# Second attention: two of eight heads masked by an integer product on GpSimd, links and additive mask made by ScalarE

## Chip, cores and metric

The kernel runs on one core of a Trainium2 chip. The metric is the device time of one execution in microseconds (us); a kernel's time is the median of several runs. TensorE is called PE in the profile, VectorE DVE, ScalarE ACT, GpSimd POOL, SyncE SP.

## What is computed

64 graphs of 256 nodes with 256 features pass through two layers. Layer 0 is attention with a feed-forward net, layer 1 a masked attention whose part around the change is:

```python
q, k, v = heads(features @ Wq), heads(features @ Wk), heads(features @ Wv)   # 8 heads of 32
e = jnp.einsum('whqd,whkd->whqk', q, k)
e = jnp.where(e >= 0, e, ALPHA * e)
attn = jax.nn.softmax(jnp.where(adj[:, None] > 0, e, NEG), axis=-1)
h = jnp.einsum('whqk,whkd->whqd', attn, v)
out = _layernorm(h, g1, b1)
out = jnp.concatenate([out, features], axis=-1) @ Wffn.T
out = _layernorm(out, g2, b2) + features
```

A node attends only to its links (adj > 0); a node without a link attends to all nodes alike.

## The kernel before

Three parts follow each other and overlap at their ends: the first attention, the feed-forward net and `attention_second`, which the change edits. A second copy of the last two parts, built with a tag, stands in a branch that is taken only for other kinds of edges.

The second attention is a software pipeline over the 64 graphs. Each engine runs the same sequence of slots, eight (`H`) to a graph. The table `AT` says in which slot after a graph's start each stage runs; stage s of a graph runs in slot `AT[s]`, so it stands in slot number `AT[s] % 8` of some turn, and eight slots later the next graph's follows. Within a slot an engine takes its stages in the order in which they stand in its function, and waits in that order; nothing is reordered when the kernel runs. In one slot, therefore, stages of up to seven graphs stand side by side. "head_due" stages (S, max, ST, relu, add, exp) run in every slot, for one head each.

For a graph: the adjacency, and its transpose, are loaded (slot 4). VectorE makes `linked` (1 where the transposed adjacency is over 0, line 2149) and `mask` (NEG where the adjacency is 0, line 2155), both in slots with number 7. TensorE counts the links of each column (2284), VectorE makes `any_link` of it (2085), and GpSimd `far` = any_link − linked (2010): 1 for a pair without a link, 0 for a node with no link at all. The scores S of a head (2204) give on VectorE, with `mask` added, the largest linked score of each row (max, 2108). Two small VectorE steps per graph turn these into offsets (2116 and 2121, slot number 0), which TensorE transposes (2277, slot 1) and VectorE splits into rows (2093, 2095); SP stores and reloads them. The transposed scores of a head are made in a PSUM bank, one of two (ST, 2193); ScalarE applies a Relu in place (1902); the stage "add" adds to the same bank first `far` times a diagonal matrix with a large negative value (the far-matmul, 2179) and then the linear part and the offset (2182); ScalarE takes the exponential into `prob` (1896). The same bank is used again two heads later.

GpSimd adds the two halves of `prob` of two heads (`half_sum`, 2000, in slots 7, 1, 3 and 5), TensorE multiplies `prob` with the values (2300) and sums `half_sum` (2310). Then: the heads are turned back (2251), VectorE scales them (2131, slot 3) and takes the norm's statistics (2038 to 2049, slot 4), GpSimd makes the root and the shift (1984, 1986), ScalarE z1 (1921, slot 5), TensorE turns it (2259, slot 6), ScalarE and VectorE split it into two halves (1928, 2055), TensorE multiplies with the output weights (2164 to 2166, slots 7 and 0), VectorE makes y of it (2067, slot 1) and its statistics (slot 2), GpSimd root and shift, ScalarE z (1937, slot 4), GpSimd the affine part in three passes (2017, 2021, 2024, slot 5), and SP stores the result.

The order of VectorE's stages in its function is: hl, q_lo and k_lo (2061), y, xl (2072), rinv (2077), any, max_rows, max, offset, hs, stats0, zero_q (2142), linked, mask, stats1. GpSimd's: halved, the two roots, far, affine. ScalarE's: exp, relu, evac (1907), evac_sums (1914), z1, hh, z, the copies of q and k (1947), xh (1954), v_out (1962).

Of the kernel before, what the change touches and what calls it, by code (L numbers as in the profile page):

```python
# [6 lines left out]
ALU = mybir.AluOpType  # L7
# [7 lines left out]
P = 128  # L15
# [1603 lines left out]
def attention_second(nc, ctx, x_in, x_out, adj, adj_t, scr, scr_m, ident, late, banks, first_rows, old, finished, before, tag):  # L1619
# [12 lines left out]

    AT = {"load": 4, "load_adj": 4, "xT": 8, "xh": 8, "xl": 9, "q": 10, "q_hi": 10, "q_lo": 11, "linked": 7, "k": 12, "k_hi": 12, "k_lo": 13,
          "count": 9, "any": 9, "v": 14, "v_out": 14, "zero_q": 12, "far": 10, "store_qk": 13, "mask": 15, "S": 17, "max": 17,
          "offset": 24, "turn_max": 25, "max_rows": 26, "store_m": 26, "ST": 28, "relu": 28, "add": 29, "exp": 29, "halved": 31, "sums0": 37, "sums1": 39, "values": 33, "res": 45,
          "evac": 40, "evac_sums": 39, "turn_sum": 40, "rinv": 41, "turn_heads": 43, "hs": 43, "stats0": 44, "z1": 45, "turn_z": 46, "hh": 46, "hl": 47,
          "out_x": 47, "out": 48, "y": 49, "stats1": 50, "z": 52, "affine": 53, "store": 55}
    STEPS_TAIL = AT["store"] // H
# [27 lines left out]
    if True:  # L1666
# [48 lines left out]
        linked = sb("linked", [P, 2, NT, N], F16)  # L1715
        any_link = sb("any_link", [P, 2, N], F16)
        far = sb("far", [P, RING, NT, N], BF16)
        junk = sb("junk", [P, 2, NT, N], BF16)
        neg_max = sb("neg_max", [P, 2, MROWS], F32)
        neg_some = sb("neg_some", [P, 2, MROWS], F32)  # L1720
# [17 lines left out]
        shift = [sb(f"shift{i}", [P, NT], F32) for i in range(2)]  # L1738
        nw = [norm_scratch(ctx, nc, f"{L}nw{i}", NT) for i in range(2)]
        touch = sb("touch", [P, 4, 1], F32)  # L1740

        score = [banks[f"score{i}"][:].rearrange("p (t n) -> p t n", t=NT) for i in range(2)]
        score_t = [banks[f"pair{i}"][:].rearrange("p (t n) -> p t n", t=NT) for i in range(2)]
# [23 lines left out]
        counted = sem("counted")  # L1767
        any_ready = sem("any_ready")
        far_ready = sem("far_ready")
        mask_ready = again("mask_ready")  # L1770
        scores_done = sem("scores_done")
        max_done = sem("max_done")
# [32 lines left out]
        ROOTS = 2  # L1805
        AFF = 3
        LOADS = 6 * 16
        def column(h, it):

            return (h % HQ) * DC * NT + (h // HQ) * NT + it  # L1810
# [73 lines left out]
        def scalar(act):  # L1884
            def slot(t, h):
                if True:
# [69 lines left out]
                    if bp := due(t, h, "v_out"):  # L1956
                        act.wait_ge(proj_done, past["proj_done"] + count(bp, 4, 4))
                        if number(bp) == EARLY:
                            wait_old(act, "low_done")
                        if (n := after(back(bp, RING), HALVES, HALVES)) is not None:  # L1960
                            act.wait_ge(values_done, n)
                        nc.scalar.activation(values[bp[1] % RING].rearrange("p t n -> p (t n)"), proj[:], ACT.Copy).then_inc(v_ready, 1)

            return slot

        def gpsimd(pool):
            def first_constants(n):
                pool.wait_ge(finished["roots"][0], 2 * (n - 1))
                wait_old(pool, "row_out", "split")
                nc.gpsimd.memset(first_rows[KQ:P, :, 1], SHIFT).then_inc(stack_set, 1)  # L1970
                pool.wait_ge(stack_set, 1)
                pool.wait_ge(prep, 1)

            def late_constants():
                wait_old(pool, "down_done", "roots")
                nc.gpsimd.memset(late_rows[KQ:P, :, 1], SHIFT).then_inc(stack_set, 1)
                pool.wait_ge(stack_set, 2)

            def root(b, k, used):
                s = nw[k]  # L1980
                pool.wait_ge(seed_chain[k], count(b, SEEDS, SEEDS))
                if (n := after(back(b, 1), 1, 1)) is not None:
                    pool.wait_ge(used, n)
                nc.gpsimd.tensor_tensor(s["root"][:], s["var"][:], minus_halves[:], ALU.pow).then_inc(root_chain[k], 1)  # L1984
                pool.wait_ge(root_chain[k], count(b, ROOTS, 1))
                nc.gpsimd.tensor_tensor(shift[k][:], s["neg_mean"][:], s["root"][:], ALU.mult).then_inc(root_chain[k], 1)

            def slot(t, h):
                if True:
                    if number(t) == LATE and h == 0:  # L1990
                        late_constants()
                    if half := half_due(t, h, "halved"):
                        bv, k = half
                        pool.wait_ge(exp_done, past["exp_done"] + count(bv, H, 2 * k + 2))
                        if number(bv) == 0 and k == 0:
                            wait_old(pool, "y_ready")
                        if k % 2 == 0 and (n := after(back(bv, 1), 2, k // 2 + 1)) is not None:
                            pool.wait_ge(sums_done, n)
                        pair = prob[:, 2 * k:2 * k + 2]
                        nc.gpsimd.tensor_tensor(half_sum[:, 2 * k:2 * k + 2], pair[:, :, 0:N], pair[:, :, N:2 * N], ALU.add).then_inc(half_done, 1)  # L2000
                    if bg := due(t, h, "stats0"):
                        root(bg, 0, z1_ready)
                    if bg := due(t, h, "stats1"):
                        root(bg, 1, z_ready)
                    if ba := due(t, h, "far"):
                        i = ba[1] % 2
                        pool.wait_ge(any_ready, count(ba, 1, 1))
                        if (n := after(back(ba, RING), H, H)) is not None:
                            pool.wait_ge(added, n)
                        nc.gpsimd.tensor_tensor(far[:, ba[1] % RING], any_link[:, i].unsqueeze(1).to_broadcast([P, NT, N]), linked[:, i],  # L2010
                                                ALU.subtract).then_inc(far_ready, 1)
                    if bz := due(t, h, "affine"):
                        i = bz[1] % 2
                        pool.wait_ge(z_ready, count(bz, 1, 1))
                        if number(bz) == 0:
                            wait_old(pool, "out_stored0", "out_stored1")
                        nc.gpsimd.tensor_tensor(z[:, i], z[:, i], vrow[:, 0:1].to_broadcast([P, NT, D]), ALU.mult).then_inc(affine, 1)
                        pool.wait_ge(affine, count(bz, AFF, 1))
                        if exists(back(bz, 2)):
                            pool.wait_ge(out_stored[i], past["out_stored"] + uses(back(bz, 2), 2) * 16)  # L2020
                        nc.gpsimd.tensor_tensor(z_out[:, i], z[:, i], vrow[:, 1:2].to_broadcast([P, NT, D]), ALU.add).then_inc(affine, 1)
                        pool.wait_ge(affine, count(bz, AFF, 2))
                        pool.wait_ge(res_loaded[i], past["res_loaded"] + uses(bz, 2) * 16)
                        nc.gpsimd.tensor_tensor(z_out[:, i], z_out[:, i], res[:, i], ALU.add).then_inc(affine, 1)

            return slot, first_constants

        def vector(dve):
            def first_constants(n):
                nc.vector.memset(minus_halves[:], -0.5)  # L2030
                nc.vector.memset(offset[:], 0.0).then_inc(prep, 1)
                dve.wait_ge(prep, 1)

# [17 lines left out]
            def slot(t, h):  # L2051
                if True:
# [84 lines left out]
                    if bp := due(t, h, "zero_q"):  # L2137
# [3 lines left out]
                        parts = qk[:, i, 0:2].rearrange("p k (c n) -> p (k c) n", c=DC)  # L2141
                        nc.vector.tensor_tensor(parts, parts, any_link[:, i].unsqueeze(1).to_broadcast([P, 2 * DC, N]),
                                                ALU.mult).then_inc(q_zeroed, 1)
                    if ba := due(t, h, "linked"):
                        i = ba[1] % 2
                        dve.wait_ge(adjt_loaded[i], uses(ba, 2) * 16)
                        if (n := after(back(ba, 2), 1, 1)) is not None:
                            dve.wait_ge(far_ready, n)
                        nc.vector.tensor_scalar(linked[:, i], adjt_sb[:, i], 0.0, None, ALU.is_gt).then_inc(linked_ready, 1)
                    if ba := due(t, h, "mask"):  # L2150
                        i = ba[1] % 2
                        dve.wait_ge(adj_loaded[i], past["adj_loaded"] + uses(ba, 2) * 16)
                        if (n := after(back(ba, 2), H, H)) is not None:
# [7 lines left out]
        def tensor(pe):  # L2161
# [6 lines left out]
            def slot(t, h):  # L2168
                if True:
                    if one := head_due(t, h, "add"):  # L2170
# [5 lines left out]
                        if he == 0:  # L2176
                            pe.wait_ge(max_loaded[r4], past["max_loaded"] + uses(be, RING) * 16)
                            pe.wait_ge(far_ready, count(be, 1, 1))
                        nc.tensor.matmul(score_t[s].rearrange("p t n -> p (t n)"), far_ident[:], far[:, r4].rearrange("p t n -> p (t n)"),  # L2179
                                         start=False, stop=False, skip_group_check=True)  # L2180
                        for jt in range(NT):
                            last = nc.tensor.matmul(score_t[s][:, jt], stack[r4][0:KS, 1, a, c * N + jt * P:c * N + (jt + 1) * P],  # L2182
                                                    stack[r4][0:KS, 0, a, c * N:(c + 1) * N], start=False, stop=True, skip_group_check=True)
# [102 lines left out]
                    if half := half_due(t, h, "values"):  # L2286
                        bv, k = half
                        c, jt = k // 2, k % 2
                        r4 = bv[1] % RING
                        pe.wait_ge(exp_done, past["exp_done"] + count(bv, H, HQ * (c + 1)))  # L2290
                        if k == 0:
                            pe.wait_ge(v_ready, past["v_ready"] + count(bv, 1, 1))
                            if number(bv) == 0:
                                wait_old(pe, "y_ready")
                            if (n := after(back(bv, 1), 1, 1)) is not None:
                                pe.wait_ge(heads_out, past["heads_out"] + n)
# [501 lines left out]
```

## Time and profile before

| | us |
|---|---|
| median of 3 runs (1 core) | 3117.26 |
| lowest, highest | 3116.36, 3118.22 |
| profiled execution: time | 3120.98 |
| profiled execution: span, first to last instruction | 3117.4 |
| busy in the span: PE, DVE, ACT, POOL | 3014.1, 2487.2, 1998.1, 1673.0 |

The span is what the trace covers; the rest of the execution's time lies around it. Busy times are sums over an engine's instructions where overlaps count once; a matmul's end is modelled, so a TensorE that is busy all the time is not one at its peak. A timeline row gives an instruction's start in the span, its length, its line and its tiles; neighbouring instructions of a kind are merged into one row with their count. Tiles that share memory with earlier parts go by the earlier name: `prob` is f_gh, `half_sum` f_xb, the score banks bank_pairs (transposed) and bank_score.

### The profile page before, as it was taken

What the parts mean: (1) busy time and instruction counts of PE and PEld (TensorE: products, weight loads), DVE (VectorE), ACT (ScalarE), POOL (GpSimd) and SP (SyncE); (2) the same over time, 40 slices, a digit from 0 to 9 for tenths busy, and PEclk for the clock granted to TensorE, in tenths of its full rate; (3) what the DMA queues carried; (4) which work ended last, traced back from release to release, by engine and by line L of the source; (5) the groups of instructions that cost most, each with busy time, mean ns of one, the idle gap of its engine ahead of it and who ended that gap; (6) DMA issues with size and microseconds to landing.
All of it is one profiled execution on the core that took longest, in us unless ns stands there. A gap on an engine that the chain in (4) does not pass through costs nothing.

```text
span 3117.4 us, 75377 instructions
## 1 busy us (share of the span) xinstructions
PE 3014.1 (97%) x27909; PEld 2052.1 (66%) x27909; DVE 2487.2 (80%) x6763; ACT 1998.1 (64%) x3703; POOL 1673.0 (54%) x1512
## 2 busy tenths in 40 slices
PE   7999999999999989999999999999999999999994
PEld 4666666666666656666666667777777777777773
DVE  5888888888888876666666668888888888888882
ACT  4666665666666555666666657777777777777773
POOL 2555555555555553434344444666666666666664
PEclk9999999999999999999999999999999999999997
DMA  5445444444444432332323234444444444444430
GB/s 165 139 137 154 131 139 132 144 134 140 138 131 141 133 113 80 68 82 75 82 68 82 68 122 131 140 144 141 139 142 143 142 141 137 137 137 137 143 124 30
DMA packets 360385, 382.56 MB, mean 123 GB/s; under 512 B 101312, under 2 KB 268864, under 8 KB 360000
## 3 DMA queue, kind: packets, MB, share of 16 engines
q1 hardware_dynamic: 358848, 376.04, 39.4%
q8 instruction: 226, 3.70, 0.5%
q10 hardware_dynamic: 1152, 1.52, 0.2%
q14 instruction: 159, 1.30, 0.1%
HBM read 242.16 MB, written 118.49 MB: 116 GB/s over the span
## 4 chain that ended last, share of the span: by engine, by line
PE 74%; POOL 8%; DVE 7%; issue 7%; ACT 2%; DMA 1%; SPq 0%; POOLq 0%; DVEq 0%; ACTq 0%
PE bank_down L2300 4%; PE bank_pairs L2179 4%; PE bank_score L1581 4%; PE bank_down L2583 3%; PE bank_down L2585 3%; PE bank_down L2584 3%; PE bank_pairs L2583 3%; PE bank_pairs L2584 3%; PE bank_pairs L2182 3%; PE bank_pairs L2585 3%; PE bank_score L2204 3%; PE bank_pairs L2193 3%; PE bank_proj L2164 3%; PE bank_proj L2166 3%; PE bank_proj L2165 3%
## 5 line engine op out<-in xcount | busy, mean ns | idle before, releaser
L2533 DVE TENSOR_TENSOR f_gl<-f_act,f_gh 128x512 f16<-128x512 f32 x256 | 283.5, 1108 | 227.2 <-ACT f_act L2451 226.9
L1896 ACT ACTIVATE f_gh<-bank_pairs 128x512 f32<-128x512 f32 x512 | 304.2, 594 | 242.4 <-PE bank_pairs L2182 242.2
L2108 DVE CUSTOM_DVE_ANT_0 b_junk<-bank_score,b_mask 128x256 bf16<-128x256 f32 x1024 | 390.4, 419 | 38.9 <-issue 38.2
L1414 DVE TENSOR_TENSOR a_linked<-a_prob,a_mask 128x1024 f32<-128x1024 f32 x256 | 356.8, 1394 | 3.6 <-ACT a_prob L1209 3.6
L2000 POOL TENSOR_TENSOR f_xb<-f_gh 128x512 f32<-128x512 f32 x256 | 335.8, 1312 | 32.8 <-ACT f_gh L1896 32.5
L2446 ACT ACTIVATE f_gh<-bank_pairs,s_f_b 128x512 f16<-128x512 f32 x256 | 175.4, 685 | 247.5 <-PE bank_pairs L2585 247.5
L1984 POOL TENSOR_TENSOR b_nw_root<-b_nw_var,b_minus_halves 128x2 f32<-128x2 f32 x128 | 112.6, 880 | 402.3 <-DVE b_nw_neg_mean L2049 402.3
L1209 ACT ACTIVATE a_prob<-bank_down 128x1024 f32<-128x1024 f32 x256 | 259.4, 1013 | 107.2 <-PE bank_down L1495 102.1
L1407 DVE TENSOR_REDUCE a_neg_max<-bank_pairs 128x4 f32<-128x1024 f32 x256 | 307.3, 1201 | 0.8 <-PE bank_pairs L1508 0.8
L1902 ACT ACTIVATE bank_pairs<-bank_pairs 128x512 f32<-128x512 f32 x512 | 305.5, 597 | 0.0
L2583 PE MATMUL bank_down<-s_w,f_gh 128*128 128x256 f16 x1024 | 279.1, 273 | 0.8 <-DVE f_gl L2533 0.8
L2585 PE MATMUL bank_down<-s_w,f_gl 128*128 128x256 f16 x1024 | 279.1, 273 | 0.0
L2584 PE MATMUL bank_down<-s_w,f_gh 128*128 128x256 f16 x1024 | 279.1, 273 | 0.0
L1459 DVE SCALAR_TENSOR_TENSOR a_qk<-bank_proj,a_vcol,a_qk 128x256 f16<-128x256 f32 x256 | 112.2, 479 | 132.4 <-ACT a_qk L1221 132.4
L2179 PE MATMUL bank_pairs<-b_far,far_ident 128*128 128x512 bf16 x512 | 196.3, 383 | 8.4 <-ACT bank_pairs L1902 7.5
L2583 PE MATMUL bank_pairs<-f_x_parts,s_w 128*128 128x512 f16 x512 | 194.5, 380 | 0.0
L2584 PE MATMUL bank_pairs<-f_x_parts,s_w 128*128 128x512 f16 x512 | 194.4, 380 | 0.0
L2585 PE MATMUL bank_pairs<-f_x_parts,s_w 128*128 128x512 f16 x512 | 194.3, 380 | 0.0
L1322 POOL TENSOR_TENSOR a_xl<-a_x_sb,a_xh 128x512 f16<-128x512 f32 x64 | 75.3, 1176 | 205.3 <-ACT a_xh L1239 199.6
L2490 POOL TENSOR_TENSOR f_z<-f_z,s_f_vrow 128x1024 f32<-128x1024 f32 x32 | 75.8, 2368 | 189.4 <-ACT f_z L2466 189.4
L2451 ACT ACTIVATE f_act<-bank_pairs,s_f_b 128x512 f32<-128x512 f32 x256 | 174.1, 680 | 0.0
L1317 POOL TENSOR_TENSOR a_max_rows<-a_max,a_max_rows 16x128 f16<-16x128 f32 x64 | 27.9, 435 | 249.1 <-ACT a_max_rows L1249 249.1
(280 smaller groups left out, 9392.8 us busy)
## 6 DMA issues: line engine op xcount, KB each, us to landing
qk_scratch<-a_qk SPq DMA_DIRECT2D x128, 256.0 KB, 2.2
qk_scratch<-b_qk SPq DMA_DIRECT2D x128, 256.0 KB, 2.3
a_stack_a<-qk_scratch SPq DMA_DIRECT2D x192, 128.0 KB, 2.7
a_stack_b<-qk_scratch SPq DMA_DIRECT2D x192, 128.0 KB, 2.7
first_rows<-qk_scratch SPq DMA_DIRECT2D x192, 128.0 KB, 2.7
f_gl<-qk_scratch SPq DMA_DIRECT2D x192, 128.0 KB, 2.7
a_x_sb<-x_t SPq DMA_DIRECT2D x64, 256.0 KB, 2.8
a_adj_sb<-adj_t SPq DMA_DIRECT2D x64, 256.0 KB, 2.9
```

The lines of the kernel that those rows point to most:

```text
L1209: nc.scalar.activation(prob[:, k].rearrange("p e n -> p (e n)"), score_t[:].rearrange("p e t n -> p (e t n)"), ACT.Exp).then_inc(exp_done, 1)
L1407: nc.vector.tensor_reduce(neg_max[:, i, 0:MROWS].rearrange("p (a c t) -> p c a t", a=HQ, c=DC)[:, c, a0:a0 + 2], score[:], AX_X, ALU.max, ...
L1414: nc.vector.tensor_tensor(linked[:, k], prob[:, k], mask[:, be[1] % 2].unsqueeze(1).to_broadcast([P, 2, NT * N]), ALU.mult).then_inc(link_ ...
L1896: nc.scalar.activation(prob[:, he], score_t[s].rearrange("p t n -> p (t n)"), ACT.Exp, scale=ALPHA).then_inc(exp_done, 1)
L1902: nc.scalar.activation(score_t[s], score_t[s], ACT.Relu, scale=SLOPE - 1.0).then_inc(relu_done, 1)
L2000: nc.gpsimd.tensor_tensor(half_sum[:, 2 * k:2 * k + 2], pair[:, :, 0:N], pair[:, :, N:2 * N], ALU.add).then_inc(half_done, 1)
L2108: last = nc.vector.tensor_tensor_reduce(junk[:, s, it], score[s][:, it], mask[:, i, it], -1.0, 3e38, ALU.add, ALU.min, neg_max[:, i, col:c ...
L2179: nc.tensor.matmul(score_t[s].rearrange("p t n -> p (t n)"), far_ident[:], far[:, r4].rearrange("p t n -> p (t n)"), start=False, stop=Fal ...
L2533: nc.vector.tensor_tensor(gl[:, bu[1] % 2, f], act32[:, f % 2], gh[:, bu[1] % 2, f], ALU.subtract).then_inc(low_done, 1)
L2583: nc.tensor.matmul(out, lhs_h, rhs_h, start=start, stop=False)
L2584: nc.tensor.matmul(out, lhs_h, rhs_l, start=False, stop=False)
L2585: return nc.tensor.matmul(out, lhs_l, rhs_h, start=False, stop=stop)
```

## The change

The exponentials of heads 0 and 4 (`KEPT`) are no longer masked ahead of the exponential: their far-matmul is left out, and GpSimd multiplies the bits of the exponentials, read as int32, in place with `keep` (1 or 0, int32), made on VectorE from `far` as 1 − far. The stage "keep" stands in slot 3 (27), "kept" in slots 6 (head 0, 30) and 2 (head 4, 34), ahead of the other stages of GpSimd. The sums of halves of the pairs with a masked head, and the values, wait for the product too. `linked` and `mask` are made by ScalarE at the end of its slot 7, with Sign and with Identity (scale −NEG, bias NEG); only the tagged copy keeps them on VectorE.

```diff
--- before.py
+++ after.py
@@ -1632,7 +1632,7 @@
 
     AT = {"load": 4, "load_adj": 4, "xT": 8, "xh": 8, "xl": 9, "q": 10, "q_hi": 10, "q_lo": 11, "linked": 7, "k": 12, "k_hi": 12, "k_lo": 13,
           "count": 9, "any": 9, "v": 14, "v_out": 14, "zero_q": 12, "far": 10, "store_qk": 13, "mask": 15, "S": 17, "max": 17,
-          ..., "add": 29, "exp": 29, "halved": 31, ...
+          ..., "add": 29, "exp": 29, "keep": 27, "kept": 30, "halved": 31, ...
           "evac": 40, "evac_sums": 39, "turn_sum": 40, "rinv": 41, "turn_heads": 43, "hs": 43, "stats0": 44, "z1": 45, "turn_z": 46, "hh": 46, "hl": 47,
           "out_x": 47, "out": 48, "y": 49, "stats1": 50, "z": 52, "affine": 53, "store": 55}
     STEPS_TAIL = AT["store"] // H
@@ -1715,6 +1715,7 @@
         linked = sb("linked", [P, 2, NT, N], F16)
         any_link = sb("any_link", [P, 2, N], F16)
         far = sb("far", [P, RING, NT, N], BF16)
+        keep = sb("keep", [P, 2, NT * N], I32)
         junk = sb("junk", [P, 2, NT, N], BF16)
         neg_max = sb("neg_max", [P, 2, MROWS], F32)
         neg_some = sb("neg_some", [P, 2, MROWS], F32)
@@ -1738,6 +1739,7 @@
         shift = [sb(f"shift{i}", [P, NT], F32) for i in range(2)]
         nw = [norm_scratch(ctx, nc, f"{L}nw{i}", NT) for i in range(2)]
         touch = sb("touch", [P, 4, 1], F32)
+        neg_column = sb("neg_column", [P, 1], F32)
 
         score = [banks[f"score{i}"][:].rearrange("p (t n) -> p t n", t=NT) for i in range(2)]
         score_t = [banks[f"pair{i}"][:].rearrange("p (t n) -> p t n", t=NT) for i in range(2)]
@@ -1767,6 +1769,8 @@
         counted = sem("counted")
         any_ready = sem("any_ready")
         far_ready = sem("far_ready")
+        keep_ready = sem("keep_ready")
+        kept = sem("kept")
         mask_ready = again("mask_ready")
         scores_done = sem("scores_done")
         max_done = sem("max_done")
@@ -1805,6 +1809,8 @@
         ROOTS = 2
         AFF = 3
         LOADS = 6 * 16
+        KEPT = (0, HQ)
+
         def column(h, it):
 
             return (h % HQ) * DC * NT + (h // HQ) * NT + it
@@ -1960,6 +1966,20 @@
                         if (n := after(back(bp, RING), HALVES, HALVES)) is not None:
                             act.wait_ge(values_done, n)
                         nc.scalar.activation(values[bp[1] % RING].rearrange("p t n -> p (t n)"), proj[:], ACT.Copy).then_inc(v_ready, 1)
+                    if not tag and (ba := due(t, h, "linked")):
+                        i = ba[1] % 2
+                        act.wait_ge(adjt_loaded[i], uses(ba, 2) * 16)
+                        if (n := after(back(ba, 2), 1, 1)) is not None:
+                            act.wait_ge(far_ready, n)
+                        nc.scalar.activation(linked[:, i], adjt_sb[:, i], ACT.Sign).then_inc(linked_ready, 1)
+                    if not tag and (ba := due(t, h, "mask")):
+                        i = ba[1] % 2
+                        act.wait_ge(adj_loaded[i], past["adj_loaded"] + uses(ba, 2) * 16)
+                        if number(ba) == 0:
+                            act.wait_ge(prep, 1)
+                        if (n := after(back(ba, 2), H, H)) is not None:
+                            act.wait_ge(max_done, n)
+                        nc.scalar.activation(mask[:, i], adj_sb[:, i], ACT.Identity, scale=-NEG, bias=neg_column[:]).then_inc(mask_ready, 1)
 
             return slot
 
@@ -1989,8 +2009,18 @@
                 if True:
                     if number(t) == LATE and h == 0:
                         late_constants()
+                    for n, he in enumerate(KEPT):
+                        at = AT["kept"] + he
+                        be = back(t, at // H)
+                        if at % H == h and exists(be):
+                            pool.wait_ge(keep_ready, count(be, 1, 1))
+                            pool.wait_ge(exp_done, past["exp_done"] + count(be, H, he + 1))
+                            nc.gpsimd.tensor_tensor(prob[:, he].bitcast(I32), prob[:, he].bitcast(I32), keep[:, be[1] % 2],
+                                                    ALU.mult).then_inc(kept, 1)
                     if half := half_due(t, h, "halved"):
                         bv, k = half
+                        if 2 * k in KEPT:
+                            pool.wait_ge(kept, count(bv, 2, KEPT.index(2 * k) + 1))
                         pool.wait_ge(exp_done, past["exp_done"] + count(bv, H, 2 * k + 2))
                         if number(bv) == 0 and k == 0:
                             wait_old(pool, "y_ready")
@@ -2028,6 +2058,7 @@
         def vector(dve):
             def first_constants(n):
                 nc.vector.memset(minus_halves[:], -0.5)
+                nc.vector.memset(neg_column[:], NEG)
                 nc.vector.memset(offset[:], 0.0).then_inc(prep, 1)
                 dve.wait_ge(prep, 1)
 
@@ -2141,13 +2172,19 @@
                         parts = qk[:, i, 0:2].rearrange("p k (c n) -> p (k c) n", c=DC)
                         nc.vector.tensor_tensor(parts, parts, any_link[:, i].unsqueeze(1).to_broadcast([P, 2 * DC, N]),
                                                 ALU.mult).then_inc(q_zeroed, 1)
-                    if ba := due(t, h, "linked"):
+                    if tag and (ba := due(t, h, "linked")):
                         i = ba[1] % 2
                         dve.wait_ge(adjt_loaded[i], uses(ba, 2) * 16)
                         if (n := after(back(ba, 2), 1, 1)) is not None:
                             dve.wait_ge(far_ready, n)
                         nc.vector.tensor_scalar(linked[:, i], adjt_sb[:, i], 0.0, None, ALU.is_gt).then_inc(linked_ready, 1)
-                    if ba := due(t, h, "mask"):
+                    if ba := due(t, h, "keep"):
+                        i = ba[1] % 2
+                        dve.wait_ge(far_ready, count(ba, 1, 1))
+                        if (n := after(back(ba, 2), 2, 2)) is not None:
+                            dve.wait_ge(kept, n)
+                        nc.vector.tensor_scalar(keep[:, i], far[:, ba[1] % RING].rearrange("p t n -> p (t n)"), -1.0, 1.0, ALU.mult, ALU.add).then_inc(keep_ready, 1)
+                    if tag and (ba := due(t, h, "mask")):
                         i = ba[1] % 2
                         dve.wait_ge(adj_loaded[i], past["adj_loaded"] + uses(ba, 2) * 16)
                         if (n := after(back(ba, 2), H, H)) is not None:
@@ -2176,8 +2213,9 @@
                         if he == 0:
                             pe.wait_ge(max_loaded[r4], past["max_loaded"] + uses(be, RING) * 16)
                             pe.wait_ge(far_ready, count(be, 1, 1))
-                        nc.tensor.matmul(score_t[s].rearrange("p t n -> p (t n)"), far_ident[:], far[:, r4].rearrange("p t n -> p (t n)"),
-                                         start=False, stop=False, skip_group_check=True)
+                        if he not in KEPT:
+                            nc.tensor.matmul(score_t[s].rearrange("p t n -> p (t n)"), far_ident[:], far[:, r4].rearrange("p t n -> p (t n)"),
+                                             start=False, stop=False, skip_group_check=True)
                         for jt in range(NT):
                             last = nc.tensor.matmul(score_t[s][:, jt], stack[r4][0:KS, 1, a, c * N + jt * P:c * N + (jt + 1) * P],
                                                     stack[r4][0:KS, 0, a, c * N:(c + 1) * N], start=False, stop=True, skip_group_check=True)
@@ -2288,6 +2326,7 @@
                         c, jt = k // 2, k % 2
                         r4 = bv[1] % RING
                         pe.wait_ge(exp_done, past["exp_done"] + count(bv, H, HQ * (c + 1)))
+                        pe.wait_ge(kept, count(bv, 2, c + 1))
                         if k == 0:
                             pe.wait_ge(v_ready, past["v_ready"] + count(bv, 1, 1))
                             if number(bv) == 0:
```

## Rows read from the trace of the kernel before

**Rows 1.** Stretch 2100:2900, busy us of PE, PEld, DVE, ACT, POOL; clock, DMA share.
```profile
2100.00:2900.00 800.00, 799.47 (x7596) 586.42 (x7595) 695.16 (x2895) 579.12 (x1134) 511.93 (x504) 1.00 0.44 140
```

**Rows 2.** Timeline of PE, 2401 to 2421 us: start, length, engine, line, operation.
```profile
2401.23 0.38 PE L2179 MATMUL bank_pairs<-b_far,far_ident 128*128 128x512 bf16 x1
2401.45 0.38 PE L2182 MATMUL bank_pairs<-first_rows 98*128 98x256 f16 x2
...
2403.10 0.39 PE L2179 MATMUL bank_pairs<-b_far,far_ident 128*128 128x512 bf16 x1
...
2407.95 0.38 PE L2204 MATMUL bank_score<-f_gl 96*128 96x256 f16 x2
...
2414.16 0.38 PE L2179 MATMUL bank_pairs<-b_far,far_ident 128*128 128x512 bf16 x1
...
2418.11 0.38 PE L2204 MATMUL bank_score<-f_gl 96*128 96x256 f16 x2
...
2419.96 0.27 PE L2166 MATMUL bank_back<-wo,b_hl 128*128 128x256 f16 x1
...
2420.29 0.38 PE L2179 MATMUL bank_pairs<-b_far,far_ident 128*128 128x512 bf16 x1
```

**Rows 3.** VectorE alone, 2401.22 to 2408.10 us: length, busy us (instructions), clock, DMA.
```profile
2401.22:2408.10 6.88, 6.68 (x30) 1.00 0.09 17
```

**Rows 4.** Timeline of DVE, 2401 to 2422 us; idle time before a row in brackets.
```profile
2407.49 0.69 DVE L2131 TENSOR_TENSOR f_y<-bank_back,b_rinv 128x512 f32<-128x512 f32 x1
2408.37 0.42 DVE L2108 CUSTOM_DVE_ANT_0 b_junk<-bank_score,b_mask 128x256 bf16<-128x256 f32 x1 [0.19 <-issue]
...
2416.29 1.05 DVE L2149 TENSOR_SCALAR b_linked<-b_adjt_sb 128x512 f16<-128x512 int32 x1
2417.26 1.50 DVE L2155 TENSOR_SCALAR b_mask<-b_adj_sb 128x512 bf16<-128x512 int32 x1
2418.69 0.41 DVE L2108 CUSTOM_DVE_ANT_0 b_junk<-bank_score,b_mask 128x256 bf16<-128x256 f32 x1
...
2419.49 0.57 DVE L2116 SCALAR_TENSOR_TENSOR b_neg_some<-b_neg_max 128x16 f32<-128x16 f32 x1
2420.10 0.17 DVE L2121 SCALAR_TENSOR_TENSOR b_offset<-b_neg_some 128x16 f32<-128x16 f32 x1
2420.27 0.69 DVE L2067 TENSOR_TENSOR f_y<-bank_back,out_row 128x512 f32<-128x512 f32 x1
```

**Rows 5.** Timeline of ACT, the same stretch.
```profile
2402.36 0.59 ACT L1902 ACTIVATE bank_pairs<-bank_pairs 128x512 f32<-128x512 f32 x1
...
2410.39 0.59 ACT L1896 ACTIVATE f_gh<-bank_pairs 128x512 f32<-128x512 f32 x1
...
2411.93 1.09 ACT L1921 ACTIVATE f_x_sb<-f_y,b_shift,b_nw_root 128x256 f32<-128x256 f32 x2 [0.46 <-POOL b_shift L1986]
...
2413.41 0.58 ACT L1902 ACTIVATE bank_pairs<-bank_pairs 128x512 f32<-128x512 f32 x1
...
2418.08 0.60 ACT L1896 ACTIVATE f_gh<-bank_pairs 128x512 f32<-128x512 f32 x1 [1.37 <-PE bank_pairs L2182]
```

**Rows 6.** Timeline of POOL, the same stretch.
```profile
2407.30 1.16 POOL L2010 TENSOR_TENSOR b_far<-b_any_link,b_linked 128x512 bf16<-128x512 f16 x1
...
2415.79 1.27 POOL L2024 TENSOR_TENSOR f_z_out<-f_z_out 128x512 f32<-128x512 f32 x1
2417.02 1.45 POOL L2000 TENSOR_TENSOR f_xb<-f_gh 128x512 f32<-128x512 f32 x1
2418.76 1.27 POOL L2000 TENSOR_TENSOR f_xb<-f_gh 128x512 f32<-128x512 f32 x1 [0.29 <-ACT f_gh L1896]
```

**Rows 7.** Groups of POOL over the whole run: busy us, mean ns, idle before.
```profile
L1984 POOL TENSOR_TENSOR b_nw_root<-b_nw_var,b_minus_halves 128x2 f32<-128x2 f32 x128 | 112.6, 880 | 402.3 <-DVE b_nw_neg_mean L2049 402.3
...
L1986 POOL TENSOR_TENSOR b_shift<-b_nw_neg_mean,b_nw_root 128x2 f32<-128x2 f32 x128 | 25.2, 197 | 10.1
```

**Rows 8.** Groups of ACT over the whole run, one of three table loads.
```profile
L2453 ACT ACT_TABLE_LOAD x1 | 1.3, 1283 | 0.0
```

More of the change, by code:

```diff
@@ L1634, in attention_second @@
           "count": 9, "any": 9, "v": 14, "v_out": 14, "zero_q": 12, "far": 10, "store_qk": 13, "mask": 15, "S": 17, "max": 17,
-          "offset": 24, "turn_max": 25, "max_rows": 26, "store_m": 26, "ST": 28, "relu": 28, "add": 29, "exp": 29, "halved": 31, "sums0": 37, "sums1": 39, "values": 33, "res": 45,
+          "offset": 24, "turn_max": 25, "max_rows": 26, "store_m": 26, "ST": 28, "relu": 28, "add": 29, "exp": 29, "keep": 27, "kept": 30, "halved": 31, "sums0": 37, "sums1": 39, "values": 33, "res": 45,
           "evac": 40, "evac_sums": 39, "turn_sum": 40, "rinv": 41, "turn_heads": 43, "hs": 43, "stats0": 44, "z1": 45, "turn_z": 46, "hh": 46, "hl": 47,
```

## Prediction

> **What bounds the kernel now.** I read the busy times of a steady stretch of the second attention first [rows 1]. 800 us hold 42 graphs of the 19.06 us found below. TensorE is busy for 99.9% of it, VectorE for 87%, ScalarE for 72%, GpSimd for 64%, and the granted clock is 1.00. A reader would stop there: TensorE bounds, and whatever takes a matmul away gains. But a graph is eight slots with one head each, and the engines hand work to each other in a fixed order, so I followed one graph engine by engine. I call a slot by its number h in the code, and eight of them a turn.
>
> TensorE [rows 2]: slot 1 begins at 2401.23, the next slot 1 at 2420.29, 19.06 us later. From slot 7 (2414.16) to the end of the last output product (2419.96 + 0.27) its matmuls follow each other gaplessly: 6.07 us. Slots 1 to 6 take 12.93 us, and here a second chain is as long. It starts with that last output product, which releases y on VectorE (2420.27; a turn earlier 2401.21). From there VectorE does not pause until the scaled heads are done at about 2408.10: busy 6.68 of 6.88 us in 30 instructions [rows 3]. Then it waits for slot 4's scores: it could have gone on at 2408.10 (2407.49 + 0.69, less the 0.08 by which links and mask overlap), but TensorE issues the scores at 2407.95 and the max starts at 2408.37, 0.27 us of slack [rows 2, 4]. It runs on to the norm's mean; GpSimd's root and shift follow, ScalarE's z1 waits for exactly that (0.46 us idle, released by the shift), exponential and Relu queue behind z1, and the Relu ends at 2413.41 + 0.58 = 2413.99 [rows 5]. Slot 7's matmul starts at 2414.16 [rows 2]. So TensorE and this chain are bounds at once.
>
> GpSimd has time left, but not without effect: some VectorE instructions end just after a GpSimd one does. The links end at 2417.34, GpSimd's pass at 2417.06; the mask at 2418.76, GpSimd's sum at 2418.47; the first half of the offset, only 16 values wide, takes 0.57 us and ends at 2420.06, GpSimd's sum at 2420.03 [rows 4, 6]. They were held by it.
>
> **The change, part by part.** Two of eight far-matmuls go. One takes TensorE 0.22 us (2401.23 to 2401.45) [rows 2]. Head 4's stands in slot 1, head 0's in slot 5. In slot 1 the loop of add, exponential, Relu and next add sets the length (Relu ends 2402.95, add 2403.10), so 0.22 us come off [rows 2, 5]. In slot 5 the exponential does not wait for the add: ScalarE comes to it at 2410.39 without an idle time, from z and the copy of k [rows 5]. There the saved matmul gives nothing. By TensorE alone: −0.22 us a turn, −14 us in 64.
>
> Links and additive mask move from VectorE to ScalarE, both in slot 7. VectorE loses 1.05 and 1.50 us [rows 4], but in slots 7 and 0, ahead of y, which waits for TensorE anyway (y at 2420.27, product done at 2420.23 [rows 2, 4]). The chain from y on gains nothing. ScalarE has 1.37 us idle ahead of slot 0's exponential; a pass of 512 values takes 0.58 to 0.60 us, and two passes of 256 from SBUF with scale and bias per row take 1.09 [rows 5]. Two passes of 512 from SBUF then lie between 1.2 and 1.7 us. At the upper end slot 0's exponential is 0.3 us late, and the Relu behind it, which would end near 2419.5, is not needed before slot 1's add at 2420.29 [rows 2]. So 0, covered by that microsecond; with the cover gone, the 0.3. Their loads are issued in slot 4, three slots ahead; the loads of the graph two behind still wait for links and mask as before, five slots after them. No DMA is added or moved on SP's queue.
>
> keep (512 values, bfloat16 in, int32 out) is new on VectorE in slot 3, right behind the scaled heads, in the chain at 2408.10. Nearest rows: the links, which end 0.28 us after the GpSimd pass that held them, and a plain pass of 512 values (the scaled heads, 0.69, the next 0.08 before its end). GpSimd's far runs from 2407.30 to 2408.46 [rows 6]. Held by it, keep ends at 2408.74 and the max starts at 2408.66, 0.29 us later than now; as a plain pass, 0.34 later; as long as the links' 1.05, 0.70. I take 0.29, as the links are the same kind of instruction; ends 0 (all inside the slack) and 0.70.
>
> The integer product is new on GpSimd, in slots 6 and 2, ahead of the sums of halves (line 2000). No row shows an integer product. Nearest are the float passes of 128x512, 1.16 us (far) to 1.27 [rows 6]; another operation can cost more, as the power of two values does (880 ns against 197 for their product) [rows 7], so the ends are 1.16 and 1.95. I take 1.27, the float passes of the same shape and width. GpSimd's 12.2 us a turn become 14.7 of 19: it has the time, and the values read the product three slots after the exponential. What is late is something else. Now GpSimd's last affine pass ends at 2417.06, two sums follow, and from 2420.03 it is idle: the offset's first half is held until then, its second half (2420.10, 0.17 us) finds GpSimd free [rows 4, 6]. After: product 2417.02 to 2418.29, first sum to 2419.56, second sum to 2420.83. The first half is ready a little earlier, about 2419.33 (the max ahead of it starts 0.42 after the scores' issue at 2418.11, 2418.53, no longer held by the mask until 2418.69 [rows 2, 4]), and ends at 2419.59. The second half then meets the second sum, already waiting, and ends at 2420.86. y starts there instead of at 2420.27: 0.59 us at the head of the chain. With the product at 1.16 it is 0.48, at 1.95 1.27; ends 0 and 1.27.
>
> The second half never waits in the trace; by its own row this term is 0 and the sum is keep's alone. But it has the first half's shape and reads SBUF twice as that does, so I take the first half's row. The Trainium skill, "SBUF — State Buffer", section "SBUF: two separate sides", says that a VectorE instruction with two SBUF inputs, or in a two-port mode, and a GpSimd one share a pair of ports, and whichever starts first locks it for its whole instruction. By that rule the second half waits out the whole second sum, which speaks against this change; by the second half's own row it would not.
>
> **Sum.** Offset 0.59 and keep 0.29 stand one behind the other on the chain: +0.88 us a turn. TensorE's own path gets longer by less: its transposed offsets in slot 1 wait for y, and the 0.22 vanishes in that wait. The terms meet in 61 turns (64 graphs; the offset belongs to the graph three behind y): +54 us, less 1 where the first graphs run without y. +53 on the profiled execution's 3120.98 (span 3117.4) is 3174; the median of the runs lies 3.7 us under that execution, so 3170.
>
> **Rivals.**
> - Faster: the held instructions do not matter, and TensorE is the one bound [rows 1]. Place: slots 1 and 5; price −0.22 us for one or both. It decides if keep costs less than its 0.27 us of slack and the offset's second half starts at once. Then 3117 − 14 = 3103, with both slots 3089. For it: 99.9%. Against: VectorE's unbroken run behind y [rows 3].
> - Only one collision: keep alone, 61 × 0.29 = 18, 3135; the offset alone, about 0.45 as the slack takes part of it, 27, 3144.
> - The product is slow: at 1.95 us +1.56 a turn, 3211. From some 3 us GpSimd itself is late for the root; 4 us means over 3260.
> - Sign lies in another table than the exponential: two loads of 1.28 us a turn [rows 8] in slot 7. With both passes they take 3.8 us; 1.37 of idle time and about 1.1 of cover leave 1.3 us, 3200. Copy, Identity, Relu and Exp share one now: the whole run has three loads, each once. By the Trainium skill, "ScalarE: Activation LUTs", section "Table sets: the hidden batching unit", functions come in named sets, cheap ones lie in every set, and a switch is about 2.7 us; with that figure the time would be some 3380, an estimate. No run here shows Sign.
> - No change: the two terms are a quarter of mine and TensorE's gain covers them, 3117.
>
> **How the numbers follow.** Both collisions 0.53; one of them 0.14; slow product 0.08; tables 0.03: slower 0.78. Within 0.2% (6 us, about what a measurement of this kernel can tell from no change) 0.08. Faster 0.14. The main case has its own range, 3155 to 3195 (product 1.16 to 1.6, keep 0.29 to 0.34). The range of 8 in 10 takes in one collision and most of no change below, and a product up to about 1.9 above: 3112 to 3210. It leaves out the faster case and the tail of slow products and tables.
>
> **What would show it.** Right: a turn near 20 us; TensorE idle ahead of slot 7's add; the offset's second half above a microsecond where it was 0.17; keep ending about 0.28 us behind far; products of about 1.3 us; VectorE idle in slots 7 and 0. Wrong: the offset's second half still at 0.17, or y still directly behind the output product; products far from 1.3; table loads in every turn; a turn under 19.06 with TensorE still gapless.

## The result, and the profile after

The changed kernel takes 3164.05 us (3164.02 to 3165.93, 3 runs) against 3117.26 before: a ratio of 1.0153, 95% interval 1.0136 to 1.017. It is slower by 47 us; 3170 was forecast. The profiled execution took 3165.93 us with a span of 3163.0.

The same stretch of the second attention as in [rows 1] (PE, PEld, DVE, ACT, POOL, clock, DMA share, GB/s):

```profile
2100.00:2900.00 800.00, 753.03 (x7103) 553.43 (x7225) 623.98 (x2750) 604.60 (x1170) 591.31 (x564) 1.00 0.43 134
```

TensorE, which had no idle time, now has 47 us of it in 800. VectorE is busy 71 us less, in part because the stretch now holds 40.4 turns instead of 42, and the granted clock is unchanged. The busiest engines all got relief or kept spare time, and the kernel is slower: the answer is in the order of the work. One turn on TensorE, against [rows 2] (the add of slot 1 no longer has a far-matmul and starts with line 2220):

```profile
2378.40 0.39 PE L2220 MATMUL bank_pairs<-f_gl 98*128 98x256 f16 x2
...
2385.67 0.38 PE L2242 MATMUL bank_score<-first_rows 96*128 96x256 f16 x2
...
2392.07 0.39 PE L2217 MATMUL bank_pairs<-b_far,far_ident 128*128 128x512 bf16 x1
...
2397.89 0.27 PE L2203 MATMUL bank_back<-wo,b_hl 128*128 128x256 f16 x1
...
2398.21 0.38 PE L2220 MATMUL bank_pairs<-f_gl 98*128 98x256 f16 x2
2398.66 0.38 PE L2242 MATMUL bank_score<-first_rows 96*128 96x256 f16 x2
2399.61 0.30 PE L2315 MATMUL bank_back<-s_ident,b_offset 128*128 128x128 f32 x1 [0.58 <-issue]
```

A turn lasts 2398.21 − 2378.40 = 19.81 us; it was 19.06. In slot 1 the transposed offset (line 2315, 2277 before) starts after 0.58 us of idle time. VectorE in the same turn, against [rows 4]:

```profile
2379.03 0.68 DVE L2098 TENSOR_TENSOR f_y<-bank_back,out_row 128x512 f32<-128x512 f32 x1
...
2385.22 0.69 DVE L2162 TENSOR_TENSOR f_y<-bank_back,b_rinv 128x512 f32<-128x512 f32 x1
2385.83 0.65 DVE L2186 TENSOR_SCALAR b_keep<-b_far 128x512 int32<-128x512 bf16 x1
2386.40 0.41 DVE L2139 CUSTOM_DVE_ANT_0 b_junk<-bank_score,b_mask 128x256 bf16<-128x256 f32 x1
...
2396.45 0.42 DVE L2139 CUSTOM_DVE_ANT_0 b_junk<-bank_score,b_mask 128x256 bf16<-128x256 f32 x1 [2.36 <-issue]
...
2397.26 0.42 DVE L2147 SCALAR_TENSOR_TENSOR b_neg_some<-b_neg_max 128x16 f32<-128x16 f32 x1
2397.72 1.19 DVE L2152 SCALAR_TENSOR_TENSOR b_offset<-b_neg_some 128x16 f32<-128x16 f32 x1
2398.83 0.68 DVE L2098 TENSOR_TENSOR f_y<-bank_back,out_row 128x512 f32<-128x512 f32 x1
```

GpSimd, against [rows 6]:

```profile
2385.03 1.16 POOL L2040 TENSOR_TENSOR b_far<-b_any_link,b_linked 128x512 bf16<-128x512 f16 x1
...
2393.81 1.27 POOL L2054 TENSOR_TENSOR f_z_out<-f_z_out 128x512 f32<-128x512 f32 x1
2395.03 1.27 POOL L2018 TENSOR_TENSOR f_gh<-f_gh,b_keep 128x512 int32<-128x512 int32 x1
2396.38 2.50 POOL L2030 TENSOR_TENSOR f_xb<-f_gh 128x512 f32<-128x512 f32 x2
```

What to see: the two sums (one row of two) end at 2398.88. The offset's second half, 16 values wide, began at 2397.72 and ends at 2398.91, 0.03 us behind them; it took 0.17 us before. y starts at 2398.83, while the output product was done at 2397.89 + 0.27 = 2398.16: 0.67 us late, 0.04 before. keep ends at 2386.48, 0.29 us behind far (2386.19), and slot 4's max starts 0.73 us behind the issue of its scores (2385.67), where it was 0.42 in [rows 2, 4]: keep holds it for 0.31. And the 2.36 us that links and mask left free on VectorE stand as idle time in slots 7 and 0, ahead of all this.

ScalarE, the Relu that slot 7's add waits for and the end of slot 7, against [rows 5]:

```profile
2391.43 0.58 ACT L1908 ACTIVATE bank_pairs<-bank_pairs 128x512 f32<-128x512 f32 x1
...
2394.46 0.62 ACT L1974 ACTIVATE b_linked<-b_adjt_sb 128x512 f16<-128x512 int32 x1
2394.98 0.71 ACT L1982 ACTIVATE b_mask<-b_adj_sb,b_neg_column 128x512 bf16<-128x512 int32 x1
2396.01 0.60 ACT L1902 ACTIVATE f_gh<-bank_pairs 128x512 f32<-128x512 f32 x1 [0.31 <-PE bank_pairs L2220]
```

The two passes fit into the idle time, of which 0.31 us is left, and the exponential still waits for TensorE. The Relu ends at 2392.01, 0.06 us ahead of the add at 2392.07; in [rows 2, 5] it was 0.17.

### The profile page after: what moved, and what is told of

Same layout as the page of the kernel before. It is cut to its first block, busy times and chain, and to the rows that moved or that the text cites. A ratio compares the mean times of both kernels' runs of the same rounds, so it can differ in the third digit from the quotient of the medians.

```text
span 3163.0 us, 75574 instructions
## 1 busy us (share of the span) xinstructions
PE 2985.3 (94%) x27593; PEld 2035.1 (64%) x27781; DVE 2421.6 (77%) x6700; ACT 2073.6 (66%) x3831; POOL 1830.5 (58%) x1640
## 4 chain that ended last, share of the span: by engine, by line
PE 56%; DVE 13%; issue 12%; POOL 12%; ACT 5%; DMA 1%; SPq 0%; POOLq 0%; DVEq 0%; ACTq 0%
PE bank_score L1581 4%; PE bank_down L2622 3%; PE bank_down L2624 3%; PE bank_down L2623 3%; PE bank_pairs L2622 3%; PE bank_pairs L2624 3%; PE bank_pairs L2623 3%; POOL f_xb L2030 3%; PE bank_pairs L2220 2%; POOL a_z L1346 2%; POOL a_hl L1313 2%; PE bank_back L2201 2%; PE bank_score L2242 2%; PE bank_pairs L2231 2%; PE bank_down L1495 2%
## 5 line engine op out<-in xcount | busy, mean ns | idle before, releaser
L2018 POOL TENSOR_TENSOR f_gh<-f_gh,b_keep 128x512 int32<-128x512 int32 x128 | 162.8, 1272 | 33.0 <-ACT f_gh L1902 32.9
```

## The experiments

The theory: two VectorE instructions are held by GpSimd ones (the offset's second half by the second sum, keep by far), and both lengthen the chain that starts at y. Rival 1: the longer queue of GpSimd is the cost. Rival 2: the two passes on ScalarE are. Turns are means of 47 in the one profiled execution of each kernel, from the starts of one exponential (in the run with links and mask alone, of y: 2057.5 to 2953.5 us); ratios are against runs of the kernel before made beside them (median 3117.7 us for the first four experiments, 3119.1 for the others).

| kernel | us | ratio (95%) | turn, us |
|---|---|---|---|
| before | 3117.26 | | 19.07 |
| changed | 3164.05 | 1.0153 (1.0136 to 1.017) | 19.81 |
| keep in slot 7 | 3155.67 | 1.0125 (1.011 to 1.0139) | 19.69 |
| second sum behind the offset | 3124.73 | 1.0026 (1.0015 to 1.0038) | 19.19 |
| both | 3113.68 | 0.9987 (0.9978 to 0.9995) | 18.99 |
| before, two far-matmuls left out | 3114.07 | 0.9994 (0.9985 to 1.0003) | 19.00 |
| before, links and mask on ScalarE | 3118.92 | 1.0 (0.9991 to 1.0009) | 19.06 |
| changed, second sum in two instructions | 3132.34 | 1.0042 (1.0027 to 1.0057) | 19.27 |
| both, values first in slot 1 | 3108.61 | 0.9965 (0.9952 to 0.9979) | 18.88 |
| before, values first in slot 1 | 3120.97 | 1.0006 (0.9997 to 1.0015) | 19.11 |

**keep moved** to a slot where VectorE is idle:

```diff
-          ... "keep": 27, "kept": 30 ...
+          ... "keep": 23, "kept": 30 ...
```

> The changed kernel with keep moved from slot 3 to slot 7, where VectorE is idle now. My theory (keep and the offset's second half each lengthen VectorE's chain from y to slot 7's add): keep's 0.3 us a turn goes, the offset's 0.65 stays, less what the slack ahead of slot 4's max takes: a turn of 19.5 us instead of 19.8, 3142 to 3150 us. Rival 1 (GpSimd's longer queue itself is the cost): no change, 3164. Rival 2 (the two passes on ScalarE are the cost): no change, 3164.

3155.67: less was gained than the theory gave, a turn of 19.69 us where 19.5 was expected. Both rivals said no change. Rows of VectorE, TensorE and GpSimd:

```profile
2381.39 0.42 DVE L2139 CUSTOM_DVE_ANT_0 b_junk<-bank_score,b_mask 128x256 bf16<-128x256 f32 x1 [0.19 <-issue]
...
2389.31 1.05 DVE L2186 TENSOR_SCALAR b_keep<-b_far 128x512 int32<-128x512 bf16 x1
...
2394.01 0.68 DVE L2098 TENSOR_TENSOR f_y<-bank_back,out_row 128x512 f32<-128x512 f32 x1
```

```profile
2392.98 0.27 PE L2203 MATMUL bank_back<-wo,b_hl 128*128 128x256 f16 x1
```

```profile
2390.03 1.45 POOL L2018 TENSOR_TENSOR f_gh<-f_gh,b_keep 128x512 int32<-128x512 int32 x1
2391.57 2.49 POOL L2030 TENSOR_TENSOR f_xb<-f_gh 128x512 f32<-128x512 f32 x2
```

Two things differ from the theory. Slot 4's max still waits 0.19 us for its scores although y is late: TensorE is late too, so the slack ahead of the max takes nothing off the offset's delay (the run without far-matmuls shows why). And keep is not free in its new place. It takes longer there (1046 ns, as it waits out a whole affine pass), the product behind it starts before keep ends (2390.36) and takes 1.45 us instead of 1.27, both sums end later, and y starts 0.76 us behind the output product (2393.25) instead of 0.67. So, with the offset late, moving keep is worth only 0.12 us a turn.

**Second sum behind the offset**, so that nothing stands in front of the offset's second half:

```diff
                         if 2 * k in KEPT:
                             pool.wait_ge(kept, count(bv, 2, KEPT.index(2 * k) + 1))
+                        if k == 1 and exists(back(bv, -1)):
+                            pool.wait_ge(offset_done, count(back(bv, -1), 1, 1))
```

> The changed kernel with GpSimd's second sum of a turn waiting until the offset is done, so that the offset's second half meets no GpSimd instruction. My theory: the second half is 0.17 us again, y starts right behind the output product, only keep's delay stays: a turn near 19.2 us, 3118 to 3130 us. Rival 1 (GpSimd's longer queue is the cost): a wait added to that queue makes it later still, 3164 or slower. Rival 2 (ScalarE's passes): no change, 3164.

3124.73. A wait was added to GpSimd's queue and the kernel got 39 us faster; this rules rival 1 out. The groups of VectorE and GpSimd from 2100 to 2900 us (count, busy us, mean ns, idle time before and its releaser):

```profile
L2100 DVE TENSOR_TENSOR f_y<-bank_back,out_row 128x512 f32<-128x512 f32 x42 | 29.1, 692 | 12.5 <-PE bank_back L2205 12.5
...
L2154 DVE SCALAR_TENSOR_TENSOR b_offset<-b_neg_some 128x16 f32<-128x16 f32 x42 | 7.3, 175 | 1.4
```

```profile
L2032 POOL TENSOR_TENSOR f_xb<-f_gh 128x512 f32<-128x512 f32 x168 | 220.9, 1315 | 16.8 <-DVE b_offset L2154 13.5
```

The second half is back at 175 ns, y waits for the output product again, and GpSimd pays 13.5 us of waits in 42 turns for it, 0.3 a turn, off the path.

**Both edits.**

> The changed kernel with both edits: keep in slot 7, and the second sum behind the offset. My theory: both terms are gone and the two far-matmuls show: slot 1's 0.22 us a turn, 3100 to 3106 us; if slot 5's counts too, 3090. Rivals 1 and 2: 3164 or slower, as GpSimd and ScalarE do the same work.

3113.68: the cost of the change is gone, and the kernel is faster than before by 0.13%, but 8 to 14 us slower than the theory gave. The next run says why.

**Two far-matmuls left out**, with nothing in their place: heads 0 and 4 attend to unlinked nodes too.

```diff
-                        nc.tensor.matmul(score_t[s]..., far_ident[:], far[:, r4]..., ...)
+                        if he % HQ:
+                            nc.tensor.matmul(score_t[s]..., far_ident[:], far[:, r4]..., ...)
```

> The kernel before with the far-matmuls of heads 0 and 4 left out and nothing in their place, so that these two heads attend to unlinked nodes too. My theory: slot 1's 0.22 us comes off and slot 5's does not, as ScalarE's z and k copy set the exponential there: 3101 to 3106 us. Rival (TensorE bounds everywhere): both come off, 3089. If VectorE's chain has no slack of its own: 3117.

3114.07, within the noise of no change, where 3101 to 3106 was expected: TensorE does 0.43 us less a turn and the turn shrinks by 0.07. Slot 1 in its timeline, of TensorE and then of VectorE:

```profile
2412.78 0.38 PE L2183 MATMUL bank_pairs<-first_rows 98*128 98x256 f16 x2
2413.01 0.38 PE L2194 MATMUL bank_pairs<-first_rows 96*128 96x256 f16 x2
2413.23 0.38 PE L2205 MATMUL bank_score<-f_gl 96*128 96x256 f16 x2
2413.56 0.30 PE L2278 MATMUL bank_back<-s_ident,b_offset 128*128 128x128 f32 x1
```

```profile
2411.97 0.59 DVE L2116 SCALAR_TENSOR_TENSOR b_neg_some<-b_neg_max 128x16 f32<-128x16 f32 x1
2412.59 0.18 DVE L2121 SCALAR_TENSOR_TENSOR b_offset<-b_neg_some 128x16 f32<-128x16 f32 x1
2412.77 0.69 DVE L2067 TENSOR_TENSOR f_y<-bank_back,out_row 128x512 f32<-128x512 f32 x1
```

Each pair of products takes 0.22 us, so TensorE is through with the scores at 2413.45. The transposed offset starts at 2413.56, 0.10 us after y's end at 2413.46: it writes the bank that y reads. The same two in the kernel before:

```profile
2402.11 0.27 PE L2277 MATMUL bank_back<-s_ident,b_offset 128*128 128x128 f32 x1
```

```profile
2401.22 0.69 DVE L2067 TENSOR_TENSOR f_y<-bank_back,out_row 128x512 f32<-128x512 f32 x1
```

There it started 0.20 us after y's end (2401.91). So no more than 0.10 of slot 1's 0.22 us could come off before TensorE waits for y. The matmul saved in slot 5 gave nothing, as expected: TensorE now waits for ScalarE's Relu ahead of slot 6's add.

```profile
2423.23 0.38 PE L2183 MATMUL bank_pairs<-f_gl 98*128 98x256 f16 x2 [0.45 <-ACT bank_pairs L1902]
```

(About half of these 0.45 us is the far-matmul of slot 6, whose record the trace lacks.) The wait for y also explains the first run: a late y passes on to the next slots through TensorE whole, and not only through VectorE's chain with its slack.

**Links and mask on ScalarE alone**, on the kernel before (the `linked` and `mask` hunks of the change and the constant column, nothing else).

> The kernel before with links and additive mask moved to ScalarE, and nothing else of the change. My theory: VectorE gets free in slots 7 and 0 only, ahead of y, which waits for the output product; the turn stays 19.07 us, 3114 to 3121 us. Rival 2 (the two passes delay ScalarE's slot 0): over 3125. Rival 3 (VectorE's load as such counts, 2.5 us a turn taken away): below 3105.

3118.92, a ratio of 1.0. VectorE has this row in slot 0:

```profile
2398.86 0.42 DVE L2124 CUSTOM_DVE_ANT_0 b_junk<-bank_score,b_mask 128x256 bf16<-128x256 f32 x1 [2.16 <-issue]
```

It waits 2.16 us for the scores where before it had none to wait: the whole relief became idle time. So the passes on ScalarE cost nothing (rival 2 falls), and relieving VectorE in these slots gives nothing.

**Second sum in two instructions.** GpSimd's pass of 1.27 us becomes two of half the width.

```diff
+                        if k == 1:
+                            nc.gpsimd.tensor_tensor(half_sum[:, 2 * k], pair[:, 0, 0:N], pair[:, 0, N:2 * N], ALU.add)
+                            nc.gpsimd.tensor_tensor(half_sum[:, 2 * k + 1], pair[:, 1, 0:N], pair[:, 1, N:2 * N], ALU.add).then_inc(half_done, 1)
+                        else:
-                        nc.gpsimd.tensor_tensor(half_sum[:, 2 * k:2 * k + 2], ...).then_inc(half_done, 1)
+                            nc.gpsimd.tensor_tensor(half_sum[:, 2 * k:2 * k + 2], ...).then_inc(half_done, 1)
```

> The changed kernel with GpSimd's second sum of a turn done in two instructions of one head each, the rest as it is. My theory (VectorE's offset waits until the one GpSimd instruction that stands in front of it ends): its second half falls from 1.19 us to about 0.7, y comes about 0.5 us earlier, 3130 to 3142 us, though GpSimd has one instruction more per turn. Rival 1 (the length of GpSimd's queue): one instruction more makes it slower, 3166 or more.

3132.34. GpSimd does more (2 x 728 ns instead of 1.27 us) and the kernel is 32 us faster than the changed one. The groups:

```profile
L2156 DVE SCALAR_TENSOR_TENSOR b_offset<-b_neg_some 128x16 f32<-128x16 f32 x41 | 26.7, 651 | 1.4
```

```profile
L2031 POOL TENSOR_TENSOR f_xb<-f_gh 128x256 f32<-128x256 f32 x41 | 29.9, 728 | 0.0
L2032 POOL TENSOR_TENSOR f_xb<-f_gh 128x256 f32<-128x256 f32 x41 | 29.9, 728 | 0.0
```

The second half falls from 1192 to 651 ns, by 0.54 us, and the instruction in front of it shrank by 0.54. At both lengths it waited out the one GpSimd instruction in front of it.

**Both edits, and TensorE's values moved into the wait for y** (the values' stage ahead of `turn_max` and `count` on TensorE; `any` behind `max` on VectorE, so that the later link count holds nothing up).

> Both edits (keep in slot 7, second sum behind the offset), and in slot 1 the values ahead of the transposed offset and the link count on TensorE, any_link behind the max on VectorE. My theory after the run without far-matmuls: in slot 1 TensorE's wait for y takes the place of the far-matmul, since the transposed offset goes into the bank that y reads; with the values in that wait another 0.15 us a turn come off, 3100 to 3107 us. If VectorE's chain from y sets the turn by itself: as with both edits alone, 3114, or slower.

3108.61, 0.9965 (0.9952 to 0.9979): the best version, 10 us under the kernel before. The turn is 0.11 us shorter than with both edits alone, where 0.15 was expected; the intervals of the two ratios just touch (0.9979 and 0.9978).

**The new order alone**, on the kernel before.

> The kernel before with the new order of slot 1 alone, no masking on GpSimd. My theory: TensorE has only 0.1 us idle in slot 1, so 3110 to 3118 us; the gain of the new order needs the far-matmul gone. If the order alone is the gain: 3107 or less.

3120.97, no change within the interval, its median 3 us above the expected band. The order gains only where the far-matmul is gone.

## Why the prediction was right, and where its terms were off

- *What bounds.* Right that TensorE's 99.9% hid a second bound, which starts at y: less work for TensorE alone gave 0.07 us a turn, less for VectorE in slots 7 and 0 gave nothing. Only in part right is the chain behind y. TensorE's own way, from y through the transposed offset, had 0.10 us to spare; VectorE's run had the 0.27 ahead of slot 4's max that the forecast read, and 0.11 more ahead of slot 7's add that it put at nothing.
- *Offset, +0.59 a turn.* Right in place and cause, a little small: y came 0.63 us later (0.67 against 0.04). The product is followed by the first sum with a gap of 0.08 us, since that waits for it, which I had left out. Taken away it is worth 0.62 a turn beside keep (19.81 to 19.19) and 0.70 without it (19.69 to 18.99, where y had been 0.76 late): each time about what y was late. That the second half would wait, which no row of before showed, was taken from the first half's row; here it is shown three ways: 1192 ns with a full sum in front, 651 with half of one, 175 with none. By the port rule of the Trainium skill, "SBUF — State Buffer", section "SBUF: two separate sides", it is blocked for the whole instruction of the other engine, and these three rows agree.
- *keep, +0.29 a turn.* Right in what it does (it ended 0.29 us behind far, the links' 0.28, and held slot 4's max for 0.31), too large in what it costs: 0.20 a turn with the offset on time (19.19 against 18.99). This is the step that failed: the forecast said that TensorE and the chain "are bounds at once" and charged keep's delay in full, though by its own rows the Relu ended 0.17 us ahead of slot 7's add. With keep the two are 0.06 apart, so 0.11 of the delay was slack. Beside the late offset, moving keep gave only 0.12 (19.81 to 19.69), as in slot 7 it made y 0.09 later.
- *Far-matmuls.* The forecast said that slot 1's 0.22 us vanish in TensorE's wait for y. Most of it did; slot 4's scores still come 0.09 us sooner behind y (6.64 us against 6.73), a term that the forecast left out. The faster rival's price of −14 us did not hold: the same wait takes all but 0.07 us a turn with y on time too. As transposed offset and y meet in one bank, −0.22 was not to be had in this order.
- *ScalarE.* Right: 622 and 711 ns fit into the 1.37 us. The three table loads are still three, so here Sign asked for no table beside the exponential's. By the Trainium skill, "ScalarE: Activation LUTs", section "What ACT_TABLE_LOAD costs", a pass whose scale and bias stand in the instruction takes 186 ns plus 0.833 ns a value, and each operand per row 93 ns more: for 512 values 613 ns, an estimate from that page. The 622 and the difference of 89 agree.
- *Product.* 1272 ns, as the float passes; the slow product did not come, and the capacity was there.
- *Sum.* +0.88 forecast, +0.75 measured. The rows of a turn give it: y 0.63 later, the max held for 0.31, less 0.11 of slack ahead of slot 7's add, less the 0.09 by which the scores come sooner, together 0.74. With 61 to 63 turns the +0.75 is 46 to 47 us, the measured difference.
- *What the profile would show.* TensorE waits ahead of slot 7's add and y is late, as forecast; the largest wait on TensorE, 0.58 us ahead of the transposed offset, stood in the forecast only as a clause of the sum.

Left open: why the new order gained 0.11 us a turn where 0.15 was expected; no run was made for that.

## What to carry to other kernels

Before giving an engine with spare time more work, look at what else it stops: here a 16-value instruction waited 1.0 us because a GpSimd pass, harmless by its own share, now ran back to back with the one before it. Order decides more than load: one added wait gave back 39 of the 47 us. And before a matmul is saved, ask what the next instruction in that queue waits for; behind a gapless engine a wait can stand that is almost due, here 0.10 us away.

## What the runs showed of the hardware

An int32 product of 128x512 on GpSimd takes 1272 ns (1263 to 1280 in 128 instructions), no more than a float pass of that shape. A VectorE instruction of 16 values took 175, 651 or 1192 ns according to the GpSimd instruction ahead of it. Turning 512 bfloat16 values into int32 on VectorE took 417 ns where no GpSimd instruction stood in the way, 632 on average in slot 3 and 1046 where it waited out a whole pass. An int32 product that started 0.33 us before this instruction ended took 1450 ns.
